# Sums of exponentials: three chained adding DMAs against two separate ones, with other work moved between engines

### What does this kernel compute?

```python
h = layernorm(x)
shift, scale, gate = split(silu(cond) @ mod_w + mod_b, 3)
h = h * (scale + 1) + shift
q, k, v = split_heads(h @ w_qkv)                    # 16 heads of 32 values
q, k = rope(layernorm(q, q_norm_w)), rope(layernorm(k, k_norm_w))
attn = softmax(q @ k.T / sqrt(32))                  # per head, 512 x 512
out = x + (attn @ v) @ w_out * gate
```

### What does the change do?

Key tiles are added in pairs: tile 1 onto tile 0 and tile 3 onto tile 2, by two DMAs that do not wait for each other. TensorE makes a product with ones for each pair: the first after scores_by_key(s, 3), the second in the next step where the one product was. ScalarE moves the first product out of PSUM, VectorE adds the second to it, and ScalarE takes the logarithm of the result. The scaling of the attention output (scale_o) moves from VectorE to GpSimd. The high and low parts of the output tile move from VectorE to ScalarE (output_high) and GpSimd (output_low). On VectorE the normalization and statistics of x and a sum of squares move from the end of a step to the head of the next. The transposed silu lies in the buffer of the gate, and GpSimd's first rotations do not wait for the modulation. At the end the last group waits for its second DMA as the others do.

```diff
@@ -45,11 +45,8 @@
         return 0 <= g < NS
 
 
-    def sum_buffer(g):
-        return 2 * (g % 2)
-
-    def probs_buffer(g, t):
-        return 1 if t % 2 else (sum_buffer(g) if t == 0 else 2 - sum_buffer(g))
+    def probs_buffer(t):
+        return 1 if t % 2 else t
 
 
     def raw_count(n, j):
...
@@ -160,7 +159,7 @@
         bias_rows = [vals[:, 0, 0, :], vals[:, 0, 1, :], sum_inv[:]]
         cond_sb = oT[0:NB, 0, 0, :]
         silu_sb = squares[0:NB, :]
-        siluT = pair_part[:, 0:2 * DT, :].rearrange("p h r -> p (h r)").rearrange("p (c b) -> p c b", c=DT)
+        siluT = gate[:, 0:DT * E].rearrange("p (c b) -> p c b", c=DT)
         parts_sb = oT[:, 0, 1:4, :]
         mod_sb = oT[0:NB, 0, 1:4, :]
         sel_first = gated[:, P:2 * P]
@@ -351,7 +350,9 @@
                     if g == 0:
                         pe.wait_ge(mod_out, 4)
                 if t == 1 and g >= 2:
-                    pe.wait_ge(sum_ln, g - 1)
+                    pe.wait_ge(sum_added, g - 1)
+                if t == 3 and g >= 1:
+                    pe.wait_ge(first_summed, g)
                 if n > 0:
                     pe.wait_ge(max_out, 2 * n)
                 if g > 0:
@@ -409,16 +410,16 @@
                 for i in range(HG):
                     h = HG * (g % NG) + i
                     mm = pe.matmul(O[head_rows(i), :], vals[:, b % 2, t, E * h:E * (h + 1)],
-                                   probs[:, probs_buffer(g, t), i, :],
+                                   probs[:, probs_buffer(t), i, :],
                                    start=(t == 0), stop=(t == TT - 1), skip_group_check=True)
                 mm.then_inc(pv_step, 1)
 
-            def add_over_keys(g, bank, buffers):
-
-                for m, a in enumerate(buffers):
-                    for i in range(HG):
-                        mm = pe.matmul(bank[head_rows(i), :], ones_r[:, 0:E].bitcast(F32), probs[:, a, i, :],
-                                       start=(m == 0), stop=(m == len(buffers) - 1), skip_group_check=True)
+            def add_over_keys(g, t, bank):
+
+                pe.wait_ge(first_added if t == 0 else second_added, 16 * (g + 1))
+                for i in range(HG):
+                    mm = pe.matmul(bank[head_rows(i), :], ones_r[:, 0:E].bitcast(F32), probs[:, t, i, :],
+                                   start=True, stop=True, skip_group_check=True)
                 mm.then_inc(ones_done, 1)
 
             pe.wait_ge(consts, 5)
@@ -511,10 +512,9 @@
 
                 scores_by_key(s, 1)
                 if s > 0:
-                    pe.wait_ge(third_added, 16 * s)
                     if group(s + 1):
                         pe.wait_ge(max_out, 2 * TT * (s + 1) + 2)
-                    add_over_keys(s - 1, MB[:, 0, :], (sum_buffer(s - 1),))
+                    add_over_keys(s - 1, 2, MB[:, 0, :])
                 weigh_values(s, 0)
                 if group(s + 1):
                     scores_by_query(s + 1, 1)
@@ -552,6 +552,9 @@
                     project_last(0, 0, 2)
 
                 scores_by_key(s, 3)
+                if group(s + 1):
+                    pe.wait_ge(max_out, 2 * TT * (s + 1) + 6)
+                add_over_keys(s, 0, MB[:, 0, :])
                 weigh_values(s, 2)
                 if group(s + 1):
                     scores_by_query(s + 1, 3)
@@ -559,7 +562,7 @@
                     pe.wait_ge(raw_out, raw_count(s + 6, 0))
                     project(s + 6, 1, Y[:])
                 if s == LAST:
-                    pe.wait_ge(sum_ln, s)
+                    pe.wait_ge(first_summed, NS)
                     project_last(1, 0, 2)
                     pe.wait_ge(y_gated, s - 3)
                     project_last(2, 0, 2)
@@ -567,8 +570,7 @@
             for t in range(3):
                 project_last(t, 2, 3)
             weigh_values(LAST, 3)
-            pe.wait_ge(second_added, 16 * NS)
-            add_over_keys(LAST, SM[:, 0, :], (sum_buffer(LAST), probs_buffer(LAST, 3)))
+            add_over_keys(LAST, 2, SM[:, 0, :])
             project_last(3, 0, 3)
             pe.wait_ge(last_low, NG)
             for t in range(TT):
@@ -665,13 +667,24 @@
                     act.wait_ge(o_low, TT * (b - 1))
                 act.activation(oT[:, b % 2, g % NG, :], O[:], ACT.Copy).then_inc(o_out, 1)
 
-            def log_sums(g, bank):
-                act.wait_ge(ones_done, g + 1)
+            def output_high(n):
+                b, cols = n // TT, slice((n % TT) * P, (n % TT + 1) * P)
+                act.wait_ge(o_scaled, NG * (b + 1))
+                if n > 0:
+                    act.wait_ge(y_done, n)
+                act.activation(o_hi[:], oT[:, b % 2, :, cols], ACT.Copy).then_inc(o_high, 1)
+
+            def move_first_sum(g):
+                act.wait_ge(ones_done, 2 * g + 1)
                 if g > 0:
                     act.wait_ge(o_scaled, g)
                 else:
                     act.wait_ge(parts_out, 3)
-                act.activation(sum_inv[:], bank, ACT.Ln).then_inc(sum_ln, 1)
+                act.activation(sum_inv[:], MB[:, 0, :], ACT.Copy).then_inc(first_summed, 1)
+
+            def log_sums(g):
+                act.wait_ge(sum_added, g + 1)
+                act.activation(sum_inv[:], sum_inv[:], ACT.Ln).then_inc(sum_ln, 1)
 
             def inverse_sums(g):
                 act.wait_ge(sum_ln, g + 1)
@@ -683,23 +696,22 @@
                     act.wait_ge(s_done, n + 1)
                     if t == 0:
                         if g > 0:
-                            act.wait_ge(pv_step, n - 1)
-                            act.wait_ge(second_added, 16 * g)
+                            act.wait_ge(ones_done, 2 * g - 1)
                         else:
                             act.wait_ge(w_low[0], 1)
                             act.wait_ge(w_low[1], 1)
                     elif t == 1 and g > 0:
                         act.wait_ge(pv_step, n - 1)
-                        act.wait_ge(third_added, 16 * g)
+                        act.wait_ge(second_added, 16 * g)
                     elif t == 2:
                         if g > 0:
-                            act.wait_ge(ones_done, g)
+                            act.wait_ge(ones_done, 2 * g)
                         else:
                             act.wait_ge(mod_partial, 3)
                     elif t == 3:
                         act.wait_ge(pv_step, n - 1)
                         act.wait_ge(first_added, 16 * (g + 1))
-                a = probs_buffer(g, t)
+                a = probs_buffer(t)
                 if half == 0:
                     act.activation(probs[:, a, 2:4, :], SM[:], ACT.Exp).then_inc(s_exp, 1)
                 else:
@@ -777,10 +789,9 @@
                 if tile(s + 4):
                     move_v(s + 4, Y[:])
                 key_exponentials(s, 1, 0)
-                if s > 0:
-                    log_sums(s - 1, MB[:, 0, :])
                 key_exponentials(s, 1, 1)
                 if s > 0:
+                    log_sums(s - 1)
                     inverse_sums(s - 1)
                 if tile(s + 6):
                     x_high(s + 6)
@@ -789,6 +800,8 @@
 
                 key_exponentials(s, 2, 0)
                 key_exponentials(s, 2, 1)
+                if s == LAST:
+                    output_high(s - 4)
                 if s == 1:
                     act.wait_ge(ld_wout, 16)
                     act.activation(wout_hi[:], wout_raw, ACT.Copy).then_inc(wout_high, 1)
@@ -796,10 +809,13 @@
                 if tile(s + 6):
                     move_qk(s + 6, 0, Y[:])
                 key_exponentials(s, 3, 0)
+                move_first_sum(s)
                 key_exponentials(s, 3, 1)
                 if tile(s + 6):
                     square(s + 6, 0)
-            log_sums(LAST, SM[:, 0, :])
+                if 0 <= s - 4 and s < LAST:
+                    output_high(s - 4)
+            log_sums(LAST)
             inverse_sums(LAST)
 
         @block.vector
@@ -938,11 +954,10 @@
                     dve.tensor_reduce(heads[:, 2 * half:2 * half + 2, 0], bank[:], AX.X, ALU.max, negate=True
                                       ).then_inc(max_out, 1)
 
-            def scale_o(g):
-                o = oT[:, (g // NG) % 2, g % NG, :]
-                dve.wait_ge(sum_ready, g + 1)
-                dve.wait_ge(o_out, g + 1)
-                dve.tensor_tensor(o, o, sum_inv[:], ALU.mult).then_inc(o_scaled, 1)
+            def add_sums(g, bank):
+                dve.wait_ge(ones_done, 2 * g + 2)
+                dve.wait_ge(first_summed, g + 1)
+                dve.tensor_tensor(sum_inv[:], sum_inv[:], bank, ALU.add).then_inc(sum_added, 1)
 
             def apply_gate(n, bank, to):
                 dve.wait_ge(y_done, n + 1)
@@ -951,16 +966,6 @@
                 if 0 < n < NT - TT:
                     dve.wait_ge(res_added, n)
                 dve.tensor_tensor(to, bank, gate[:], ALU.mult).then_inc(y_gated, 1)
-
-            def output_parts(n):
```

(66 more changed lines are left out.)

### What does the profiler show before the change?

How to read it: one execution, slowest core, us unless ns; L and a number is a source line. 1 busy time by engine, 2 the same in 40 slices (tenths; PEclk the granted TensorE clock), 3 DMA queues, 4 the chain that set the end, 5 groups by cost and what they waited for, 6 DMA issues and landing times.

```text
span 1991.3 us, 31004 instructions
## 1 busy us (share of the span) xinstructions
PE 1683.6 (85%) x11822; PEld 978.9 (49%) x11822; DVE 1355.7 (68%) x1714; ACT 961.4 (48%) x1420; POOL 654.3 (33%) x648
## 2 busy tenths in 40 slices
PE   6578888888888889989888998988898888888777
PEld 4444455455454455555455554554455455554333
DVE  8366667677676677778677776776787677666443
ACT  3244545544444545555454554555554455554432
POOL 2433233233233333334323432332343233333111
PEclk9788999999998999999999999999999999998878
DMA  5035566666566566666666666665666667666665
GB/s 197 12 75 100 112 153 149 141 140 140 129 140 138 123 154 140 140 155 149 149 135 155 140 152 134 148 154 123 153 143 143 139 144 159 133 130 137 142 134 141
DMA packets 64512, 272.40 MB, mean 137 GB/s; under 512 B 7648, under 2 KB 7648, under 8 KB 39920
## 3 DMA queue, kind: packets, MB, share of 16 engines
q0 software_dynamic: 27504, 200.29, 51.2%
q1 hardware_dynamic: 36864, 70.14, 10.6%
HBM read 53.25 MB, written 16.88 MB: 35 GB/s over the span
## 4 chain that ended last, share of the span: by engine, by line
DMA 50%; PE 22%; DVE 11%; POOL 10%; issue 6%; ACT 0%; SPq 0%; POOLq 0%; DVEq 0%; ACTq 0%
DMA probs<-probs 49%; PE Y L321 8%; PE MB L420 4%; POOL rows L1158 4%; PE O L411 4%; DVE rows L915 3%; DVE newton L888 3%; POOL rows L1161 3%; POOL pair_part L1153 2%; PE SM L362 1%; PE SA L298 1%; DVE cst L938 1%; DMA rows<-in_L_cond_mod_w_dram 1%; DVE rstd L890 1%; PE SA L392 1%
## 5 line engine op out<-in xcount | busy, mean ns | idle before, releaser
L938 DVE TENSOR_REDUCE cst<-SM 128x2 fp32r<-128x1024 f32 x256 | 311.7, 1218 | 502.7 <-PE MB L362 502.7
L1175 POOL DMA_DIRECT2D probs<-probs x191 | 165.6, 867 | 946.4 <-ACT probs L706 490.4
L704 ACT ACTIVATE probs<-SM 128x1024 f32<-128x1024 f32 x256 | 262.4, 1025 | 400.0 <-PE SM L396 208.2
L938 DVE TENSOR_REDUCE cst<-MB 128x2 fp32r<-128x1024 f32 x256 | 311.5, 1217 | 0.0
L411 PE MATMUL O<-probs,vals 128*32 128x512 f32 x2048 | 291.0, 642 | 0.0
L706 ACT ACTIVATE probs<-SA 128x1024 f32<-128x1024 f32 x256 | 260.9, 1019 | 0.0
L308 PE MATMUL Y<-wqkv_hi,hT_hi 128*128 128x512 f32 x724 | 221.4, 428 | 1.7 <-ACT hT_hi L590 1.7
L621 ACT ACTIVATE rows<-Y 128x512 f32<-128x512 f32 x123 | 73.7, 599 | 307.6 <-PE Y L315 307.6
L362 PEld LDWEIGHTS SM<-qk_hi 32*128 32x128 f32 x512 | 53.7, 186 | 316.7 <-issue 223.1
L311 PE MATMUL Y<-wqkv_hi,hT_lo 128*128 128x512 f32 x724 | 198.8, 397 | 2.4 <-DVE hT_lo L921 2.4
L362 PE MATMUL SM<-qk_hi 32*128 32x512 f32 x512 | 131.1, 498 | 79.9 <-ACT probs L704 77.1
(11 more groups left out here) (195 smaller groups left out, 3315.5 us busy)
## 6 DMA issues: line engine op xcount, KB each, us to landing
probs<-probs POOLq DMA_DIRECT2D x191, 1024.0 KB, 7.6
xin<-in_x_dram SPq DMA_DIRECT2D x62, 256.0 KB, 7.1
xres<-in_x_dram SPq DMA_DIRECT2D x60, 256.0 KB, 2.8
out_dram<-xres SPq DMA_DIRECT2D x60, 256.0 KB, 3.7
shift_scale<-mod_rows SPq DMA_DIRECT2D x15, 512.0 KB, 7.5
gate<-mod_rows SPq DMA_DIRECT2D x16, 256.0 KB, 5.6
probs<-in_L_cond_w_qkv_dram SPq DMA_DIRECT2D x2, 1024.0 KB, 11.1
rows<-in_L_cond_mod_w_dram SPq DMA_DIRECT2D x2, 1024.0 KB, 10.9
```

Source lines behind the costliest of these rows:

```text
L704: act.activation(probs[:, a, 2:4, :], SM[:], ACT.Exp).then_inc(s_exp, 1)
L938: dve.tensor_reduce(heads[:, 2 * half:2 * half + 2, 0], bank[:], AX.X, ALU.max, negate=True).then_inc(max_out, 1)
L1175: pool.dma_start(probs[:, sum_buffer(g)].rearrange("p h n -> p (h n)"), probs[:, probs_buffer(g, t)].rearrange("p h n -> p (h n)"), accum_ ...
```

### How fast was the old version?

| | before |
|---|---|
| timed, median of 3 (lowest to highest) | 1987.04 us (1984.98 to 1989.1) |
| profiled execution, its time | 1993.06 us |
| profiled execution, its span | 1991.3 us |
| TensorE (PE) busy | 1683.6 us, 85% of the span |
| VectorE (DVE) busy | 1355.7 us, 68% |
| ScalarE (ACT) busy | 961.4 us, 48% |
| GpSimd (POOL) busy | 654.3 us, 33% |
| software DMA queue, share of 16 engines | 51.2% |
| chain that ended last, share of `probs<-probs` DMA | 49% |
| mean granted TensorE clock | 0.956 |

### What was expected?

The prediction took the loop through two chained adding DMAs to set the period, TensorE nearly full beside it. 2.3 less 1.6, about 0.7 us over 63 steps, 44 us, perhaps 4 lost, a few gained: 1942 us, range 1900 to 1982.

### Did it help?

Change in run time: -8.5%.

| | before | changed |
|---|---|---|
| timed, median (lowest to highest) | 1986.01 us (1977.87 to 1989.1) | 1815.6 us (1812.9 to 1818.37) |
| ratio to before, 95% interval | | 0.9148 (0.9116 to 0.918) |
| span of the profiled execution | 1991.3 us | 1816.5 us |
| mean granted TensorE clock | 0.956 | 0.975 |

The change made the kernel 8.5% faster, 170 us. The forecast was 45 us.

A forecast was written before the change was run, and what follows sets the result against it.

The forecast's parts named there:

- this loop: GpSimd's first rotation, two chained adding DMAs (7.63, 6.95 us), TensorE's product with ones: sets the period; about 24 us once cut.
- the new product: One more product with ones each step, wholly on TensorE: 1.07 us added.
- the wait for the DMA: TensorE's wait for the adding DMAs in each step: 1.6 us, all of it to go.
- the new wait for the low parts: Head of a step, TensorE waiting for low parts of q and k behind VectorE's normalization and statistics: 0.5 us added.
- 2.3 less 1.6, about 0.7 us a step: Net gain in each step, waits gone less costs added; over 63 steps, 44 us.
- wait for the last maxima: TensorE's wait before turning the maxima round, no longer queued behind normalization of x: perhaps 0.5 of 0.7 us goes.
- waits for exponentials: TensorE's waits for exponentials, 1.2 us a step: 0.2 us covered by the new product.
- a few gained before the loop: Start of the kernel, ahead of the steps: a few us gained.
- perhaps 4 us lost at the end: End of the kernel: perhaps 4 us lost because the last group now also waits for a DMA.
- every step of about 28 us: Steady part of the kernel before: every step has the same chain and takes about 28 us.

The follow-up runs named there:

- the first attempt to close the loop: Kernel before with the new sums alone, plus a 1 MB copy to HBM each step that GpSimd awaits before issuing the second sum: 1827.77 us.

### Why was the prediction wrong?

**The main cause of the 170 us is the order of the adding DMAs.** In the kernel before, each step held a closed loop: output projection, gate, roots, first rotation on GpSimd, the second sum (7.6 us), the third sum behind it (7 us), the product with ones on TensorE, and again the output projection. With the new sums alone (key tiles added in pairs, a product with ones for each) the kernel took 1813.7 us; with all the moved work but the old sums it took 1979.9 us. With the new sums and a 2 MB copy to HBM in each step it took 1850.9 us, and 1964.3 us when GpSimd also waited for that copy before it issued the second of the two sums: this one wait closes the loop again, and the step goes from 26.75 to 28.88 us, where the kernel before had 29.15. Less traffic is not it: a third 1 MB DMA a step that nothing waits for cost 5 us.

**Right: what bound the kernel and that the loop would be cut.** The prediction named this loop, put it at about 24 us after the change, where it would no longer bind, and counted the new product as TensorE's own time. The chain went from 50% DMA to 2%. When TensorE made the first product twice in the changed kernel, the step grew by 0.85 us, so TensorE sets it.

**Right: the wait for the DMA and the new wait for the low parts.** TensorE's wait for the DMA, 1.6 us a step, went, as forecast. TensorE now waits 17.2 us in 38 steps, 0.45 us each, for the low parts of q and k, where 0.5 us was forecast. That size is partly luck: the forecast had VectorE spend 4.3 us on normalization and statistics ahead of the low parts, where TensorE needs them after 3.8 us, and in the changed kernel that work took only 3.1 us. The new sums alone, without the longer head of VectorE's step, had no such wait and a step of 26.12 us against 26.35 us, so the moved work costs 0.2 us a step, some 13 us in all (26.20 against 26.41 us over all 63 steps). The shorter start hides it.

**Wrong: "2.3 less 1.6, about 0.7 us a step".** The forecast took 2.3 us of waits as gone and 1.6 us as new (the product and the wait for the low parts). Measured in the middle of the kernel: 2.8 us (29.15 to 26.35). This is the step that failed. It subtracted single waits by their names, where the loop had set the whole step, and it put the time at the lower clock at nothing. Three of its terms were too small or missing, and one too large.

| per step, us | forecast | measured | from |
|---|---|---|---|
| wait for the DMA | -1.6 | -1.60 | 55.0 / 34.3, then none |
| wait for the last maxima | -0.5 | -0.68 | 23.2 / 34.3, then none |
| waits for exponentials | -0.2 | -0.95 | 40.3 / 34.3 less 8.5 / 38.0 |
| time at the lower clock | none | -0.6 (estimate) | below |
| wait for the low parts | +0.5 | +0.45 | 17.2 / 38.0 |
| second product | +1.07 | +0.85 | the product made twice |
| sum | -0.7 | -2.5 | of 2.8 |

The waits account for the whole fall of TensorE's idle time (2.8 us a step). The last 0.3 us lie in its busy time, which stayed nearly the same (25.7 and 25.6 us a step), and are not accounted for.

*Exponentials.* The sum counted only what TensorE waited for directly, and left the wait under ScalarE's name nearly untouched. But ScalarE itself waited for the same DMAs, 100.4 us in the 1,000 us from 500 to 1500 us. The old scheme swapped the buffers of the first and third key tile from group to group, so the first exponentials of a step also waited for a chained sum. ScalarE's wait for the DMA in that stretch, its timeline at one such wait, and the DMA in the chain of the kernel before:

```profile
ACT probs L704 <- DMA probs<-probs: 100.4, 54, 4.0
```

```profile
1086.53 1.02 ACT L704 ACTIVATE probs<-SM 128x1024 f32<-128x1024 f32 x1 [2.44 <-DMA probs<-probs]
```

```profile
1076.64 9.78 DMA probs<-probs
```

The sum took 9.78 us instead of 7.6, landed at 1086.42, and the exponentials of the first key tile stood for it. TensorE then waited for the exponentials, up to 2.2 us. Now the longest such wait is 0.2 us. That these waits come from the swapped buffers was read in the traces and not tested by itself.

*The names of the waits shift while the loop sets the step.* With the loop closed again around the 2 MB copy, and the buffers not swapped, TensorE waited 68.2 us for the DMA and only 15.5 us for exponentials in the same 1,000 us, though ScalarE itself again waited 84.0 us for the DMA:

```profile
ACT probs L712 <- DMA probs<-probs: 84.0, 34, 4.1
```

The step was 28.9 us. With the moved work alone and the old sums, the 23.2 us for the last maxima were gone and the 40.3 us for exponentials had become 60.7 us; the step was 28.95 us. So no single wait says what cutting the loop gives: all of TensorE's idle time goes, down to what the next limit leaves.

*The clock.* In the kernel before, TensorE's clock fell again and again to the lower of its two levels, 1.2 GHz, around the end of a wait. TensorE's timeline there at two such products one step apart, and the 10 us behind each:

```profile
508.40 1.93 PE L420 MATMUL MB<-probs,ones_r 128*32 128x512 f32 x8 [3.06 <-DMA probs<-probs]
539.94 1.06 PE L420 MATMUL MB<-probs,ones_r 128*32 128x512 f32 x8 [1.71 <-DMA probs<-probs]
```

```profile
508.40:518.64 10.24, 10.23 (x60) 4.84 (x60) 4.73 (x7) 4.66 (x8) 1.79 (x2) 0.71 0.47 90
539.94:550.18 10.24, 10.01 (x71) 5.67 (x72) 7.29 (x10) 6.04 (x9) 2.88 (x3) 1.00 0.59 118
```

The product took 1.93 us at the low clock and 1.06 us at full clock; the stretch behind it has 60 matmuls for 71. From 300 to 1600 us the clock of the kernel before was at the low level for 54.6 us in 14 stretches, that of the changed kernel never. Twelve of the stretches began between 1.7 us before and 0.7 us after the start of a product that had waited 1.7 to 3.5 us for the DMA, the other two within 0.3 us of the end of waits of 2.2 and 1.9 us for exponentials. Behind many other waits of 1.7 us the clock stayed at its full level, so the length of the wait alone doesn't tell. If half of the time at the low level is lost, that is 27.3 us in 44.6 steps, 0.6 us a step. It counts as busy time, which is why TensorE's busy time (25.7 us a step) hid it, and why the additional product seemed to cost nothing. Counted from that busy time it is a little less: of the 50 steps from the seventh on, the 36 without time at the low level had TensorE busy for 25.1 us, and all 50 for 25.6 us on average.

The Trainium skill describes the same on its page TensorE: Matmul & The Clock Gate, section "HAM oscillation — how this bites in real kernels": a wait for a DMA in each pass of a loop throttles TensorE again and again, and half of the throttled time is lost. This trace agrees that the fall comes back with the waits, in about one step of three here (14 stretches in 44.6 steps) and none once they are gone; of the loss it shows 0.5 us for 1.1 us at the low level a step, a little under half.

The run with the wait for the 2 MB copy shows that the wait for the DMA and the low clock both come with the loop. Against the same kernel without the wait, TensorE's wait for the DMA rose from 0.5 to 2.0 us a step. The low clock rose from 10.2 to 75.1 us between 300 and 1600 us, which by the same half is 0.7 us a step more in lost time. Together that is 2.2 us, and the step rose by 2.1 us.

*The last maxima.* The prediction credited VectorE's new order with this term. The moved work alone, with the old sums, did remove it, but the time then fell only from 1985.4 to 1979.9 us. The new sums alone removed it too, with VectorE's order as before, so the reordering was not needed for it. A possible reason, not tested, is that the additional product gives VectorE 0.85 us more between the maxima of the third and fourth tile.

*The product.* It was priced at 1.07 us from the chain, the time with its own fill. Made twice in a row it adds 0.85 us.

**Wrong: "a few gained before the loop".** The silu in another buffer and the missing wait of GpSimd's first rotations moved the first exponentials from 118.8 to 106.3 us. Alone, this part made the kernel 1974.1 us. The diff showed a wait for the last modulation product ahead of the first rotations; in the trace before, that product ends at 64.5 us and the rotations stand in the chain right behind it. The prediction did not look there.

**Near the number, but for another reason: "perhaps 4 us lost at the end".** From the first exponentials of the last group to the end took 43.5 us before and 46.2 us in the changed kernel. The prediction gave as the reason that the last group now also waits for a DMA. The new sums alone have this wait too, and their end took 41.8 us, less than before. The moved work alone, without it, took 50.7 us. So the loss at the end comes with the moved work; which part of it was not tested.

**The step length was taken from one fast step.** The prediction spoke of "every step of about 28 us" from the step it quoted; the mean was 29.0 us and single steps took up to 33 us. Its sum did not use the 28 us (it divides the waits by 34.4 steps in 1,000 us, which is 29.1 us each), but it never asked what the slow steps held. They are those in which a DMA landed late or the clock was low: the 14 of the 50 steps with time at the low level took 30.8 us on average, the other 36 took 28.5 us.

### What carries over to other kernels?

When a change cuts a closed loop through a DMA, don't subtract only the wait that carries the DMA's name: take the engine that will bind next, count its work a step at full clock, and add the waits that will remain, since waits for other engines that stood for the same DMA go too, and so does the low clock that came with the waits. Here that count gives 25.1 us (TensorE's busy time in steps without the low clock), 0.85 us for the new product and 0.7 us for the waits that remained, together 26.7 us; 26.35 us was measured. To see that a wait belongs to the loop, look at what the engine waited for, and what that one was itself waiting for. In an experiment that puts a wait back, read how long the stand-in takes first: the loop must come out longer than the engine that binds, or the run says nothing.

### What did the runs show of the hardware?

From 500 to 1500 us, an adding DMA inside the on-chip memory and a plain copy from there to HBM of the same size differ: 1 MB took 6.9 to 9.8 us from issue to landing (median 7.6 us) as a sum in the kernel before and 4.2 to 7.0 us (median 4.8 us) as a copy, and a 2 MB copy 6.7 to 9.0 us. That is why the first attempt to close the loop was too weak.

The scaling of the output took 682 ns on VectorE and takes 1372 ns (median) on GpSimd, twice as long, and 1601 ns in the kernel with the moved work and the old sums. GpSimd has 0% of the chain that ended last in the changed kernel. The Trainium skill says on its page GPSIMD Engine Reference, section "4.1 Engine selection", that operations with two inputs are about twice as slow there; the trace of the changed kernel agrees, and with the moved work and the old sums it was 2.3 times.
